# Linear-attention layer with conditioning: x loaded transposed and normalized by GpSimd, key maxima folded into ScalarE's exp

## What was changed

From group 2 on x is loaded a second time, transposed (the host passes `x_t`), into `xt_raw`. The per-token factors of the layer norm are turned by VectorE (`x_rows`), stored to DRAM in four small transfers, loaded again broadcast to all partitions (`rows`), and applied by GpSimd with two operations for each half of the channels (`x_scaled`). ScalarE and VectorE split the result out of SBUF. TensorE's transposes of x remain for groups 0 and 1. GpSimd no longer shifts k: VectorE forms the negated k and its minimum, and ScalarE applies it as the bias of exp, one instruction for each of 8 sequences. The normalization of y goes from GpSimd to ScalarE. GpSimd's `x_biased` moves from the end of its turn to just behind the shifts. VectorE's pairs of q maxima, q shifts, y scalings, `xt_lo` and residuals become one instruction each.

```diff
+            def load_xt(g, parity):
+                sp.dma_start(xt_raw[:, parity, :, :], xt_h[:, :, span(g, GT)]).then_inc(xt_in[parity], 16)
+            def rows_stored(g, parity):
+                wait(sp, xrow_d, g - 1)
+                wait(sp, rows_in, 16 * g - 48)
+                for n in range(4):
+                    sp.dma_start(rows_dram[parity].rearrange("k (t p) -> (k t) p", p=P)[:, 32 * n:32 * n + 32],
+                                 xr_rows[32 * n:32 * n + 2 * T, :]).then_inc(rows_out, 16)
+            def rows_loaded(g, parity):
+                wait(sp, rows_out, 64 * g - 64)
+                wait(sp, xs_d, 2 * g - 4)
+                sp.dma_start(rows[:, :, :].rearrange("p k n -> p (k n)").unsqueeze(1),
+                             rows_dram[parity:parity + 1].rearrange("o k n -> o (k n)").unsqueeze(0)
+                             .broadcast_to([P, 1, 2 * GT])).then_inc(rows_in, 16)
...
+            def x_scaled(g, parity, c):          # GpSimd
+                if c == 0:
+                    wait(pool, rows_in, 16 * g - 16)
+                    wait(pool, xt_in[parity], 8 * (g - parity))
+                xc = xt_raw[:, parity, c, :]
+                nc.gpsimd.tensor_tensor(xc, xc, rows[:, 0, :], ALU.mult).then_inc(xm_d, 1)
+                wait(pool, xm_d, 2 * g + c - 3)
+                nc.gpsimd.tensor_tensor(xc, xc, rows[:, 1, :], ALU.add).then_inc(xs_d, 1)
...
                 if O:                             # GpSimd's turn
                     shifts(i - 2)
-                    k_shifted(i, par, 1)
+                if not first(i):
+                    x_biased(i)
+                for c in range(C):
+                    if N and c == 0 and not first(i):
+                        x_scaled(i + 1, 1 - par, c)
+                    if O:
+                        h_low(i - 2, c)
+                    if N and c == 1 and not first(i):
+                        x_scaled(i + 1, 1 - par, c)
+                if B:
+                    y_scale(i - 1)
-                    for t in range(T):
-                        nc.gpsimd.tensor_scalar(y_s[:, t, :], ...).then_inc(yhat_d, 1)
-                if F and not last_turn(i):
-                    x_biased(i)
+                if S and not first(i):
+                    x_rstd(i + 3)
...
+            def x_high(g, parity, c):            # ScalarE
+                wait(act, xs_d, 2 * g + c - 3)
+                wait(act, qv_d, 4 * g)
+                nc.scalar.activation(xt_hi[:, c, :], xt_raw[:, parity, c, :], ACT.Copy).then_inc(hi_d, 1)
+            def y_hat_all(g):
+                wait(act, yr_d, 2 * g + 2)
+                for t in range(T):
+                    nc.scalar.activation(y_s[:, t, :], y_s[:, t, :], ACT.Identity, scale=yr[:, 1, t:t + 1],
+                                         bias=yr[:, 3, t:t + 1]).then_inc(yhat_d, 1)
             def k_exp(g, parity, c):
-                wait(act, ksub_d, 2 * g + c + 1)
-                nc.scalar.activation(k_t[:, parity, c, :], k_t[:, parity, c, :], ACT.Exp).then_inc(kexp_d, 1)
+                wait(act, kmax_d, 2 * g + c + 1)
+                for n in range(GB):
+                    kk = k_t[:, parity, c, n * SEQ:n * SEQ + SEQ]
+                    last = nc.scalar.activation(kk, kk, ACT.Exp, scale=-1.0, bias=kmax[:, c, n:n + 1])
+                last.then_inc(kexp_d, 1)
...
                                                  # VectorE's turn, without its first groups
+                k_masked(i, par, 0)
+                k_max(i, par, 0)
+                k_masked(i, par, 1)
                 if O:
                     z_scaled(i - 2)
+                k_max(i, par, 1)
                 if B:
                     kv_scaled(i - 1)
                 if O:
                     h_product(i - 2, 0, th_of)
                     h_product(i - 2, 1, th_of)
+                if S and not first(i):
+                    x_stats(i + 3, 1 - par)
+                q_max(i, 0)
                 if B:
                     y_sums(i - 1)
+                q_shifted(i, par, 0)
+                if B:
+                    y_scaled_all(i - 1)
                     y_stats(i - 1, (0, 1, 2, 3))
+                q_max(i, 1)
+                if not (isinstance(i, int) and i + 2 >= G):
+                    x_rows(i + 2)
+                q_shifted(i, par, 1)
+                elif N:
+                    x_low(i + 1, xt_raw[:, 1 - par, :, :])
                 if O and not last_turn(i):
-                    residual(i - 2, 0)
-                    residual(i - 2, 1)
+                    residual_all(i - 2)
...
-                if F:                             # TensorE's turn
-                    for c in range(C):
-                        if c == 0:
-                            wait(pe, xhat_d, 4 * i + 4)
-                        wait(pe, ys_d, 2 * (i - 2) + 2)
-                        for t in range(T):
-                            last = nc.tensor.transpose(bt[c][:, t * P:t * P + P], xhat[:, par, t, c * P:c * P + P],
-                                                       ident[:, :])
-                        last.then_inc(xt_d, 1)
+                if first(i):
+                    x_transposed(0)
...
+                if first(i):
+                    x_transposed(1)
```

More of the change, by code:

```diff
@@ L18, with build_layer @@
 from contextlib import ExitStack
[L21 removed]
+def build_layer(nc, x, x_t, cond_t, columns_in, b_qvk, mask_rows, wq, wk, wv, w_emb, w_out, b_out, out):
     fp32 = mybir.dt.float32
@@ L81, in build_layer @@
         xmv = sb("xmv", [P, T, 2])
-        xr = sb("xr", [P, 4, T])
-        xhat = sb("xhat", [P, 2, T, D])
+        xr = sb("xr", [P, 8, T])
+        xr_rows = sb("xr_rows", [P, 32])
+        xhat = sb("xhat", [P, T, D])
+        xt_raw = sb("xt_raw", [P, 2, C, GT])
+        rows = sb("rows", [P, 2, GT])
+        rows_dram = nc.dram_tensor("rows_dram", (2, 2, GT), fp32).ap()
         xt_hi = sb("xt_hi", [P, C, GT], f32r)
@@ L233, in steps @@
                 at(i)
[L235 to L238, removed]
+            with eng.Fori(1, G // 2 - 2) as turn:
+                body(2 * turn + 1, 1, True, True, True, True, True)
+                body(2 * turn + 2, 0, True, True, True, True, True)
+            for i in (G - 3, G - 2, G - 1):
+                at(i)
             tail()
@@ L272, in shift, with first @@
                                      ALU.add)
+        def first(i):
+            return isinstance(i, int) and i == 0
+        xt_h = x_t.rearrange("(c p) n -> p c n", p=P)
         x_h = x.rearrange("(g t p) d -> g p t d", t=T, p=P)
@@ L313, in store, with body @@
                              group_of(x_all, g).rearrange("p g (t d) -> p (g t) d", t=T)).then_inc(stored, 16)
[L315 to L319, removed]
+            def body(i, par, N, F, B, O, S):
+                if isinstance(i, int) and i < 0:
+                    return
+                if S:
+                    wait(sp, xstat_d, 4 * i + 5)
+                    load_x(i + 3, 1 - par)
+                if N and not first(i):
                     wait(sp, kadd_d, 2 * i)
                     load_off(i + 1, 1 - par)
+                if not (isinstance(i, int) and i + 2 >= G):
+                    rows_stored(i + 2, par)
                 if O and not (isinstance(i, int) and i < 3):
                     store(i - 3)
+                if not (isinstance(i, int) and i + 2 >= G):
+                    if not first(i):
+                        if not (isinstance(i, int) and i < 2):
+                            wait(sp, lo_d, 2 * i + 2)
+                        load_xt(i + 2, par)
+                    rows_loaded(i + 2, par)
             def store_half(s):
@@ L376, in x_biased, with body @@
                                         ALU.add).then_inc(xb_d, 1)
-            def body(i, par, N, F, B, O):
-                if F and not first(i):
-                    k_shifted(i, par, 0)
+            def body(i, par, N, F, B, O, S):
+                if isinstance(i, int) and i < 0:
+                    pool.wait_ge(pool_init, 5)
+                    pool.wait_ge(xmv_d, T)
+                    nc.gpsimd.tensor_scalar(xr[:, 2, :], xmv[:, :, 1], 1.0, EPS, ALU.mult, ALU.add).then_inc(xr_d, 1)
+                    pool.wait_ge(xr_d, 1)
+                    nc.gpsimd.tensor_tensor(xr[:, 0, :], xr[:, 2, :], neg_half[:, :], ALU.pow).then_inc(xr_d, 1)
+                    pool.wait_ge(xr_d, 4)
+                    for t in (2, 3):
+                        nc.gpsimd.tensor_scalar(xhat[:, t, :], x_all[:, 0, t * D:t * D + D], xr[:, 0, t:t + 1],
+                                                xr[:, 1, t:t + 1], ALU.mult, ALU.add).then_inc(xhat_d, 1)
+                    x_rstd(1)
+                    return
                 if O:
@@ L409, in body @@
-                if O:
-                    for c in range(C):
-                        h_low(i - 2, c)
-                if first(i):
-                    k_shifted(i, par, 0)
-                if F and not last_turn(i):
[L415 to L423, removed]
```

(170 more changed lines are left out.)

206 lines of the change are left out of this document (84 added, 122 removed).

## What the kernel has to compute

```python
# x (128, 64, 256) fp32; emb (128, 512); 8 heads of 32
xn = _ln(x, ln_w, ln_b)
q = xn @ Wq + bq
k = xn @ Wk + bk + (1.0 - src_mask) * -1000000.0
q = softmax(q.reshape(b, t, h, dh), axis=-1)
k = softmax(k.reshape(b, t, h, dh), axis=1)
v = ((xn @ Wv + bv) * src_mask).reshape(b, t, h, dh)
att = einsum('bnhd,bnhl->bhdl', k, v)
y = einsum('bnhd,bhdl->bnhl', q, att).reshape(b, t, d)
scale, shift = split((silu(emb) @ W_emb + b_emb)[:, None, :], 2, axis=2)
hh = _ln(y, ln2_w, ln2_b) * (1.0 + scale) + shift
return x + silu(hh) @ W_out + b_out
```

## Where the time went without the edit

| | |
|---|---|
| median of 3 runs | 321.76 us (320.66 to 323.11) |
| profiled execution | 320.57 us, span 318.8 us |
| TensorE matmul busy | 305.2 us, 96% |
| VectorE busy | 276.6 us, 87% |
| GpSimd busy | 229.2 us, 72% |
| ScalarE busy | 192.7 us, 60% |
| granted TensorE clock, mean | 0.991 |

### One profiled run, no edit

One profiled execution on the slowest core, in us unless ns is written; L12 is line 12 of the kernel. 1 busy time (PEld: TensorE's weight loads), 2 busy tenths in 40 slices (PEclk: granted clock), 3 DMA queues, 4 the chain that ended last, 5 costly groups with the idle time before them and its releaser, 6 DMA issues.

```text
span 318.8 us, 14540 instructions
## 1 busy us (share of the span) xinstructions
PE 305.2 (96%) x5650; PEld 261.3 (82%) x5650; DVE 276.6 (87%) x749; ACT 192.7 (60%) x378; POOL 229.2 (72%) x276
## 2 busy tenths in 40 slices
PE   6999989999999999999999999999999999998964
PEld 5587767889888898889888898889888898987854
DVE  3876989799898989899898989899898989889784
ACT  1556557656575757757575757657575748655350
POOL 2181479868777978878787888878787888886550
PEclk9999999999999999999999999999999999999978
DMA  6940301230504041130505041230505010100023
GB/s 218 348 117 1 103 3 37 64 105 4 167 3 148 16 132 33 62 102 0 164 0 153 11 132 33 67 98 0 164 0 153 11 66 0 67 4 4 2 69 132
DMA packets 21706, 23.84 MB, mean 75 GB/s; under 512 B 1073, under 2 KB 19121, under 8 KB 21682
## 3 DMA queue, kind: packets, MB, share of 16 engines
q1 hardware_dynamic: 20736, 22.94, 23.4%
q10 hardware_dynamic: 946, 0.57, 0.6%
HBM read 15.12 MB, written 8.39 MB: 74 GB/s over the span
## 4 chain that ended last, share of the span: by engine, by line
PE 81%; DVE 12%; issue 2%; DMA 2%; POOL 1%; ACT 1%; SPq 0%; DVEq 0%; POOLq 0%
PE bk L905 27%; PE bv L905 26%; PE by L905 13%; PE by L982 4%; PE bv L973 4%; PE by L961 4%; PE by L1059 4%; DMA q_t<-in_wv 2%; DVE ystat L784 1%; DVE h_s L759 1%; DVE y_s L775 1%; DVE xt_lo L804 1%; DVE xstat L632 1%; DVE q_s L727 1%; DVE qmax L722 1%
## 5 line engine op out<-in xcount | busy, mean ns | idle before, releaser
L509 ACT ACTIVATE k_t<-k_t 128x512 f32<-128x512 f32 x32 | 20.0, 626 | 42.9 <-POOL k_t L356 42.9
L356 POOL TENSOR_TENSOR k_t<-k_t,kmax 128x512 f32<-128x512 f32 x32 | 33.9, 1060 | 16.1 <-DVE kmax L819 16.1
L367 POOL TENSOR_TENSOR h_lo<-h_s,h_hi 128x512 fp32r<-128x512 f32 x30 | 39.1, 1325 | 2.5 <-ACT h_hi L526 1.9
L271 POOL TENSOR_TENSOR z_s<-z_s,mod_shift 128x512 f32<-128x512 f32 x30 | 30.7, 1045 | 14.2 <-DVE z_s L735 14.2
L375 POOL TENSOR_TENSOR x_all<-x_all,bo_all 128x1024 f32 (+1 forms) x16 | 38.9, 2433 | 0.0
L558 ACT ACTIVATE xhat<-x_all,xr 128x256 f32 (+1 forms) x62 | 32.2, 592 | 5.1 <-DVE xr L643 3.7
L425 POOL TENSOR_SCALAR y_s<-y_s,yr 128x256 f32<-128x256 f32 x60 | 32.8, 561 | 2.5 <-POOL yr L422 2.2
L815 DVE SCALAR_TENSOR_TENSOR k_t<-off,bk 128x512 f32<-128x512 f32 x32 | 21.8, 682 | 14.5 <-PE bk L905 14.5
L533 ACT ACTIVATE xt_hi<-by 128x512 fp32r<-128x512 f32 x32 | 17.4, 597 | 25.2 <-PE by L1059 25.2
L905 PE MATMUL bv<-w_o_hi,h_hi 128*128 128x256 f32 x120 | 32.2, 287 | 0.0
L905 PE MATMUL bv<-w_o_lo,h_hi 128*128 128x256 f32 x120 | 32.0, 288 | 0.0
(11 more groups left out here) (128 smaller groups left out, 864.3 us busy)
## 6 DMA issues: line engine op xcount, KB each, us to landing
x_all<-in_x SPq DMA_DIRECT2D x15, 512.0 KB, 4.4
out<-x_all SPq DMA_DIRECT2D x15, 512.0 KB, 3.2
off<-in_mask_rows SPq DMA_DIRECT2D x16, 256.0 KB, 3.3
x_all<-in_x SPq DMA_DIRECT2D x2, 256.0 KB, 3.4
z_s<-in_w_emb SPq DMA_DIRECT2D x1, 512.0 KB, 9.2
h_s<-in_w_emb SPq DMA_DIRECT2D x1, 512.0 KB, 11.1
out<-x_all SPq DMA_DIRECT2D x2, 256.0 KB, 2.6
y_s<-in_wk ACTq DMA_DIRECT2D x1, 256.0 KB, 4.1
```

Source lines behind the costliest of these rows:

```text
L271: return eng.tensor_tensor(z, z, mod_shift[:, c, span(g, GB)].unsqueeze(2).broadcast_to([P, GB, SEQ]), ALU.add)
L356: nc.gpsimd.tensor_tensor(kk, kk, kmax[:, c, :].unsqueeze(2).broadcast_to([P, GB, SEQ]), ALU.subtract).then_inc(ksub_d, 1)
L367: nc.gpsimd.tensor_tensor(h_lo[:, c, :], h_s[:, c, :], h_hi[:, c, :].bitcast(fp32), ALU.subtract).then_inc(hlo_d, 1)
L509: nc.scalar.activation(k_t[:, parity, c, :], k_t[:, parity, c, :], ACT.Exp).then_inc(kexp_d, 1)
```

## On the chip

Slower: a run takes 9.7% more time than it did.

| | before | after |
|---|---|---|
| median, 4 runs each | 321.95 us | 352.84 us (352.63 to 354.73) |
| ratio | | 1.097 (1.093 to 1.101), slower |
| profiled span | 318.8 us | 351.0 us |
| VectorE busy | 276.6 us, 87% | 310.9 us, 89% |
| GpSimd busy | 229.2 us, 72% | 252.2 us, 72% |

Ratios are formed without runs over 1.5% above the fastest of their kernel and against runs of the kernel before taken alongside, so a ratio can differ from the quotient of two medians.

The account below looks back on a forecast made before the run. TensorE bounds the steady part at 17.83 us a turn; its 12 us gain is cancelled by an 18.0 us GpSimd loop, about 2 us more over some 13 turns, giving 323 us, 8 times in 10 between 311 and 331 us.

Parts of the forecast that it names:

- its own terms: Over some 13 steady turns, 18.0 against 17.83 us is about 2 us more; head and tail change little.
- TensorE limits the steady part of the kernel before, at 17.83 us a turn: Steady turns before the change: TensorE has no idle time the trace shows, and the other engines wait for it.
- A loop through GpSimd closes at 18.0 us and cancels TensorE's gain: From one shift of z to the next, through GpSimd's work on x: 11.9 + 0.4 + 0.6 + 2.4 + 2.7 = 18.0 us.
- TensorE's gain: Eight transposes of x leave 14 turns, 0.87 us each: 12 us if TensorE stayed the limit, at 17.0 us a turn.
- The turn is the longer of TensorE's work and GpSimd's loop; VectorE's instructions keep the lengths they had: Steady turn: TensorE's 17.0 us set against GpSimd's loop of 18.0 us; no other engine's whole turn was summed.
- The transfers cost nothing: Steady turn: unstated in the prediction, whose loop sum has no term for the new transfers.
- ScalarE has room: Steady turn: exp in eight pieces and the normalization of y load ScalarE more, which has room; no size given.
- Head and tail change little: Stretches outside some 13 steady turns: claimed to change little, no size given.
- The way to the other side: GpSimd's operations on x nearer 1.0 us, waits overlapping: loop below 17.2 us, time near 311 us; faster by over 1%: 0.36.

## Review

### Why the prediction was wrong

The prediction was 323 us, no change (its own terms, 2 us on top of 321.8, make 324); the kernel takes 352.84, ratio 1.097 (1.093 to 1.101).

The main cause is that VectorE's two h products (tanh plus one, times z) and GpSimd's operations block each other: one engine's instruction waits until the other's has run. The change puts GpSimd's residual bias, and behind it the first operation on the transposed x, under the two products. Both operands of a product are in SBUF. In a turn (from the transposes of k on TensorE to the next ones) the pair then takes 4.30 us instead of 1.29, which makes VectorE busy for 18.9 of 19.7 us, and TensorE waits for VectorE's shift of q twice, 0.84 and 1.41 us, in a turn that had no wait before. The turn grows from 17.8 to 19.7 us, at a granted clock of 1.00 both times. With tanh put into PSUM, and GpSimd's order unchanged, the pair is back at 1.28 us. What that is worth depends on what waits behind it. The right column is a kernel in which the new transfers move 16 columns only, so that GpSimd works on old values while every instruction and wait stays:

| | transfers as changed | new transfers cut to 16 columns |
|---|---|---|
| tanh in SBUF | ratio 1.097, turn 19.7 us | 1.080 (1.067 to 1.092), turn 19.7 us |
| tanh in PSUM | 1.065 (1.048 to 1.081), turn 18.7 us | 1.024 (1.014 to 1.033), turn 18.1 us |

Of a loss of 0.097, taking the block away gives back 0.033 with the transfers in place and 0.056, about 18 us, without them. The transfers alone give back about 0.017, with intervals that nearly touch (1.093 to 1.101, and 1.067 to 1.092), and nothing in a steady turn. Both together give back 0.074, 24 of 31 us. The block is the largest single part; the transfers stand right behind it, as VectorE, once freed, waits for x, 11.7 us in eight turns.

The Trainium skill, page "SBUF — State Buffer", section "Who interferes with whom", states that a VectorE instruction with two inputs in SBUF contends with a GpSimd instruction that reads SBUF, that one with at most one SBUF input does not, apart from the two-port modes, and that the loser blocks fully. The traces agree: 4.30 us a pair with two SBUF inputs, 1.28 with one of them in PSUM.

Step by step:

- **TensorE limits the steady part of the kernel before, at 17.83 us a turn.** Right: busy in all of a 17.83 us turn.
- **A loop through GpSimd closes at 18.0 us and cancels TensorE's gain.** The loop exists: with the block and the transfers out of the way the turn is 18.1 us, GpSimd leads the chain of waits with 36%, and its stretch from the shift to the last operation on x is 12.15 us, where the prediction had 11.9 and 0.4 for waits. That the sum comes out so close is in part luck: the four operations on x take 1.29 us each and not 1.2, and hardly any wait stands between them, and the two misses cancel. But the loop was taken for the only rival to TensorE. In the changed kernel a longer one, VectorE's own turn, hid it.
- **The turn is the longer of TensorE's work and GpSimd's loop; VectorE's instructions keep the lengths they had.** This is the step that failed, and it was taken without a reason. The prediction named only the VectorE instructions on GpSimd's loop and never summed VectorE's own turn, 16.25 us before, to which the block adds 3.0; VectorE's turn became the longest, 18.9 us of work in 19.7. The trace of before had the warning. There GpSimd's 128x4 product of mean and factor stood under the h products and took 0.67 us, while a like one took 0.20:

```profile
L406 POOL TENSOR_TENSOR xr<-xmv,xr x9: 667/671/718, 106.8 to 249.7; 128x4 f32<-128x4 f32 x9
```
```profile
L422 POOL TENSOR_TENSOR yr<-yr 128x4 f32<-128x4 f32 x9 | 1.8, 200 | 0.7
```

- **The transfers cost nothing.** They were left out of the sum. They add 15 MB (38.69 against 23.84), and x lands 6.5 us after its issue instead of 4.4. Under the block this does not show in a steady turn. In turn 4, the second body of the loop at its first pass, TensorE lost 2.9 us in a wait that the profile does not name, and then ran for about 3 us at half the granted clock; with the new transfers cut to 16 columns the wait was 0.3 us and the clock 1.00. The next turn was shorter by 1.2 us than with the small transfers, so part of it was made good.
- **ScalarE has room.** Right: busy 14.5 of 19.7 us, with the eight-piece exp at 2.0 us for each half.
- **Head and tail change little.** Wrong by 10.8 us: the span up to turn 3 grew by 7.0 us and that after turn 13 by 3.8. With tanh in PSUM and the small transfers the first is still 4.0 us longer (64.9 us against 60.9). The traces show where: the block is there in turn 1 too, once. Five VectorE instructions on SBUF that make the scale and shift of the second norm stood beside no long GpSimd operation before, and took 1.32 us from the first start to the last end; in the changed kernel they stand beside GpSimd's bias and operations on x and take 4.84. Two of them before:

```profile
32.00 0.29 DVE L705 TENSOR_SCALAR mod_scale<-emb,small 128x128 f32<-128x128 f32 x1
...
32.66 0.35 DVE L707 SCALAR_TENSOR_TENSOR mod_shift<-emb,small 128x128 f32<-128x128 f32 x1
```

And after, with TensorE's wait at the end of that turn:

```profile
36.73 1.20 DVE L819 TENSOR_SCALAR mod_scale<-emb,small 128x128 f32<-128x128 f32 x1
...
39.32 1.38 DVE L821 SCALAR_TENSOR_TENSOR mod_shift<-emb,small 128x128 f32<-128x128 f32 x1
```
```profile
45.20 1.06 PE L1113 MATMUL by<-ident,k_t 128*128 128x128 f32 x8 [2.40 <-DVE y_s L917]
```

All variants of the changed kernel show this, those with tanh in PSUM too (4.3 to 4.9 us). Turn 1 takes 18.0 us there instead of 15.4. After this wait TensorE's granted clock was 0.50 for some 6.5 us and 0.85 over turn 2, where it was 1.00 before; with tanh in PSUM and small transfers that turn takes 21.3 us instead of 19.5. This is read from the traces; no run takes the block out of turn 1.
- **The way to the other side, a time near 311 us.** It needed GpSimd's operations on x near 1.0 us; undisturbed they take 1.29.

Moving GpSimd's residual bias alone to behind the shifts, in the kernel before, gave a ratio of 1.050 (1.039 to 1.061): the pair of products went to 2.62 us, but there TensorE waited 1.16 us a turn for `h_lo`, the low part of h that GpSimd makes, which the move also delays, so that run does not price the block. With the bias put back at the end of GpSimd's turn in the changed kernel the ratio is 1.066 (1.056 to 1.077) and the pair takes 1.32 us; VectorE then waits for x from DRAM instead, 1.34 us in one turn.

Open: what the block in turn 1 and the lower clock behind it each cost, the 3.8 us at the tail, the unnamed wait of turn 4, and how the changed kernel would do with tanh in PSUM and its x loaded a turn earlier, which was not tried.

### What to carry to other kernels

Before work is moved between VectorE and GpSimd, mark which VectorE instructions read two operands from SBUF, and the `tensor_scalar` ones on SBUF as well, and price whatever GpSimd will run beside them as one after the other, in the first turns too; a small GpSimd instruction that is several times longer at one place than its like elsewhere is the sign of it in a trace. Sum the whole turn of every engine that comes near the limit, not only the loop that the change seems to open. When a block is removed, look for the wait that it hid: here, with tanh moved to PSUM, about two fifths of what it was worth (0.023 of 0.056) was lost again to transfers, among them one that had been in time only because VectorE was late.

### What was not expected of the hardware

- Blocking goes both ways and by whole instructions: a product of 0.68 us takes up to 2.64, and a GpSimd operation of 1.29 takes 1.74 when the product is ahead of it.
- A VectorE `tensor_scalar` on 128x4 elements, 0.17 us long, took up to 1.10 us beside a GpSimd operation on SBUF, and one on 128x128, 0.29 us long, took 1.20. The Trainium skill's page "SBUF — State Buffer", section "Who interferes with whom", counts `tensor_scalar` among the operations that can take the port shared with GpSimd, and the trace agrees with these 1.10 and 1.20 us.
- TensorE's granted clock fell to 0.50 after it had stood idle for 2.4 us ahead of turn 2, and again after 2.9 us in turn 4, so such a wait cost more than its own length: a matmul of 128x512 that follows a wait took 0.79 us in turn 2, and 0.49 in a steady turn. In the steady turns, with waits of 0.84 and 1.41 us, the clock stayed at 1.00.
- GpSimd's `tensor_tensor` on 128x512 takes 1.04 us with a second operand that is broadcast over 64 elements, and 1.29 with a dense one.
